# Grouped-query attention stage: centred weights, exponential and gated output kept in PSUM, transposes by DMA

## The chip, the cores and the metric

The kernel runs on one core of a Trainium2 chip. The metric is the device time of one execution in microseconds (us), the median of several runs. One execution was also taken by the hardware profiler; every row below is from it.

## The reference

The reference is a two-layer decoder over 16 sequences of 128 tokens of width 512: a quantised state-space layer, a cross attention, a mixture of experts, then **grouped-query attention**, a latent cross attention and a gated feed-forward part, each added to the residual x. The change touches the grouped-query attention alone:

```
qkv = layernorm(x) @ w_qkv.T                  # 16 query heads, 16 gates, 4 key and 4 value heads, each of 128
q = rope(layernorm(q, w, b)); k = rope(layernorm(k, w, b))
attn = softmax(where(causal, q @ k.T / sqrt(128), -inf))
out = (attn @ v) * sigmoid(gate)              # keys and values shared by 4 query heads
x = x + out @ w_o.T
```

The layernorm of q and k subtracts each head's mean over its 128 elements and divides by its deviation.

## The kernel before

`build` runs the stages one after the other with a barrier between them; `stage_gqa` is the last but two. It works in **units**: 4 sets (one key/value head and its 4 query heads each) by 16 sequences make U = 64 units, and unit i is sequence i % 16 of set i // 16. L = U - NT = 48 is the first unit of the last set.

Each engine has its own list of parts with lags, which `staggered` (L72) runs as a software pipeline: in iteration n an engine does part f for unit n - lag, in the order of the list. The lists set the order of all work, by hand:

```
PE   q(n) wo(n-4) pT_t(n-2) kv(n) gate(n-1) qT_t(n-1) kT_t(n-1) oT_t(n-3) pv(n-2) scores(n-1)
DVE  rotate(n-1) residual(n-4) total(n-2) stats(n) o_low(n-3) recip(n-2) ... shift(n-1) ... normalise(n-2)
ACT  exp(n-2) q_copy(n) tanh(n-2) pT_copy(n-2) kv_copy(n) qT_copy(n-1) kT_copy(n-1) o_high(n-3)
POOL root(n) sines(n) [one piece of the next set's weights]
```

(DVE is VectorE, PE TensorE, ACT ScalarE, POOL GpSimd, SP SyncE.)

- TensorE: `project` multiplies the normalised tokens by the set's weights, each float32 operand as a high and a low bfloat16 piece, so three products (`split_matmul`, L1092 to L1094). q and gate take 12 matmuls of 512 columns, kv 12 of 256, wo (output projection) 12 of 512. `qT_t` (L2118), `kT_t` (L2112), `pT_t` (L2134) and `oT_t` (L2151) are float32 transposes of 128x128 blocks against the identity; `scores` (L2126, L2127) and `pv` (L2143) multiply float32 operands.
- VectorE: `stats` takes mean and variance per head (L2031 to L2043) and subtracts the mean from `raw` in SBUF (L2044); `rotate` multiplies by the cosines (L2049), adds the sines' product (L2052) and scales by the reciprocal deviation (five SCALAR_TENSOR_TENSOR, L2058); `shift` is the row maximum (L2013) and its scaling (L2016); `total` sums the exponentials (L2020); `normalise` divides by the sum and applies the gate (L1999); `o_low` is the low piece of the transposed output (L2004).
- GpSimd: `sines` (L1917, two instructions), `root` (L1922, a power of -1/2), and in iterations 8 to 15 of a set one of 8 pieces of the next set's weights, split into high (L1794) and low (L1796) pieces. `q(i)` waits for all 8 (`wl_ready`).
- SyncE: issues all DMAs of the stage. It loads set g + 1 (L1786, L1788) once set g is split; at unit L it loads operands of the next stage, `w_qk` (L1886) and `w_kckv` (L1887), and when `wo` has done unit L - 1, three more. In the last set the layer norm of the next stage is made per token tile on VectorE (`norm_stats`, `norm`, `norm_low`), and its two bfloat16 pieces are turned by DMA (`dma_start_transpose`, L1895), two a unit.

Ahead of the pipeline, `stage_norm` normalises the 16 token tiles (L1160, L1165) while GpSimd splits the first set's weights.

## Time and profile before

| | us |
|---|---|
| median of 3 runs | 3777.97 (3774.64 to 3778.33) |
| the profiled execution | 3777.46 |
| its span | 3775.5 |
| TensorE busy | 3207.5 (85%) |
| VectorE busy | 2807.9 (74%) |
| ScalarE busy | 1576.7 (42%) |
| GpSimd busy | 1781.6 (47%) |

The 1.96 us between span and time lie outside the instructions. The attention stage takes the stretch from about 1673 us to 2539 us of the span. A busy share of the whole says little here, since each stage has its own limit; the windows and the timeline of the stage are what is to be read.

### The profile page before, as it was taken

To read this page: it belongs to the slowest core of one execution; us is meant where nothing else is said; L and a number is where in the kernel's file an instruction comes from. 1 tells how busy PE (TensorE), PEld (TensorE's weight loads), DVE (VectorE), ACT (ScalarE), POOL (GpSimd) and SP (SyncE) were. 2 spreads that over 40 slices of the span, in tenths; PEclk is the share of its full clock that TensorE was granted. 3 is DMA by queue.
4 is the path that set the end of the run, shared out by engine and by line. 5 is a ranking of instruction groups with operands and counts; after the bars stand their busy time and mean duration, and the time that the engine had idled before them with its cause. 6 is when DMAs were issued, how large, how long until landed. Compare 5 with 4: busy or idle time off the path is not lost. (4 is left out here: it accounts for less than half of the span.)

```text
span 3775.5 us, 62296 instructions
## 1 busy us (share of the span) xinstructions
PE 3207.5 (85%) x17434; PEld 1997.2 (53%) x17434; DVE 2807.9 (74%) x4744; ACT 1576.7 (42%) x2750; POOL 1781.6 (47%) x1188
## 2 busy tenths in 40 slices
PE   2479975699899727669999999978999999979999
PEld 1268852588567514336566665644555555544444
DVE  5779966799777566278879797875887788885555
ACT  3667736677444212124343343434444444432111
POOL 1289941899501026253525253324666666650221
PEclk9689987799899658879999999989999999988999
DMA  3100011000100245220100101011000000000001
GB/s 126 45 1 1 0 45 45 1 1 0 53 23 17 106 145 139 64 82 1 39 0 0 39 0 68 14 31 44 12 11 11 11 11 11 6 20 25 25 25 44
DMA packets 74094, 126.67 MB, mean 34 GB/s; under 512 B 26878, under 2 KB 36590, under 8 KB 71186
## 3 DMA queue, kind: packets, MB, share of 16 engines
q1 hardware_dynamic: 68466, 116.92, 9.1%
q0 software_dynamic: 3920, 8.44, 1.2%
q8 instruction: 48, 0.79, 0.1%
q10 hardware_dynamic: 1616, 0.16, 0.0%
q14 instruction: 44, 0.36, 0.0%
HBM read 100.67 MB, written 20.64 MB: 32 GB/s over the span
## 5 line engine op out<-in xcount | busy, mean ns | idle before, releaser
L739 DVE TENSOR_TENSOR_SCAN X<-wq_in,pair 128x1024 f32<-128x1024 f32 x256 | 562.4, 2265 | 49.5 <-ACT wq_in L704 24.5
L781 POOL TENSOR_TENSOR X<-X,cbc 128x1024 f32<-128x1024 f32 x256 | 539.8, 2136 | 22.7 <-DVE X L739 19.9
L833 PE MATMUL pair<-X,ident_f 128*128 128x256 f32 x2048 | 486.8, 381 | 14.4 <-POOL X L781 14.4
L833 PEld LDWEIGHTS pair<-X,ident_f 128*128 128x128 f32 x2048 | 371.9, 191 | 64.2 <-POOL X L781 19.9
L704 ACT ACTIVATE wq_in<-dt,A 128x508 f32 (+1 forms) x512 | 325.3, 707 | 131.6 <-DVE X L739 131.4
L1092 PE MATMUL pair<-arena 128*128 128x512 bf16 (+1 forms) x960 | 365.0, 380 | 6.5 <-DVE arena L2004 2.3
L1093 PE MATMUL pair<-arena 128*128 128x512 bf16 (+1 forms) x960 | 365.1, 380 | 0.0
L1094 PE MATMUL pair<-arena 128*128 128x512 bf16 (+1 forms) x960 | 364.9, 380 | 0.0
L1922 POOL TENSOR_TENSOR arena<-arena,minus_half 128x5 f32<-128x5 f32 x64 | 103.3, 1614 | 482.5 <-DVE arena L2043 482.5
L2425 POOL TENSOR_TENSOR arena<-arena 128x512 f32<-128x512 f32 x192 | 241.5, 1272 | 152.8 <-DVE arena L2451 152.8
L1092 PE MATMUL pair<-arena,zh 128*128 (+2 forms) x768 | 268.5, 350 | 25.7 <-POOL arena L1796 23.4
L2431 POOL TENSOR_TENSOR arena<-arena 128x512 bf16<-128x512 f32 x192 | 222.3, 1159 | 116.8 <-ACT arena L2398 116.8
L1093 PE MATMUL pair<-arena,zh 128*128 (+2 forms) x768 | 268.7, 350 | 0.0
L1094 PE MATMUL pair<-arena,zl 128*128 (+2 forms) x768 | 268.1, 349 | 0.0
L2451 DVE TENSOR_TENSOR arena<-pair,arena 128x512 f32<-128x512 f32 x384 | 250.7, 682 | 6.3 <-PE pair L1094 4.6
L2460 DVE SCALAR_TENSOR_TENSOR X<-pair,arena,X 128x512 f32 (+1 forms) x256 | 190.5, 746 | 79.6 <-PE pair L1094 78.2
L822 PE MATMUL pair<-b_diag,dtuT 128*128 128x256 bf16 x1024 | 156.9, 277 | 13.7 <-DVE X L739 11.4
L1094 PEld LDWEIGHTS pair<-arena 128*128 128x128 bf16 (+1 forms) x960 | 94.0, 98 | 113.8 <-issue 0.8
L1092 PEld LDWEIGHTS pair<-arena 128*128 128x128 bf16 (+1 forms) x960 | 94.2, 98 | 109.4 <-issue 4.5
L1093 PEld LDWEIGHTS pair<-arena 128*128 128x128 bf16 (+1 forms) x960 | 94.0, 98 | 98.5 <-issue 1.2
L2587 POOL TENSOR_TENSOR ff_wh<-ff_wf,zero 128x1536 bf16<-128x1536 f32 x11 | 30.2, 2748 | 225.2 <-PE pair L1094 225.0
L1092 PE MATMUL pair<-zh,ff_wh 128*128 (+1 forms) x352 | 134.3, 381 | 1.8 <-PEq L1116 1.8
(396 smaller groups left out, 7460.5 us busy)
## 6 DMA issues: line engine op xcount, KB each, us to landing
arena<-in_w_qkv SPq DMA_DIRECT2D x4, 2560.0 KB, 9.0
ff_wf<-in_ff_w SPq DMA_DIRECT2D x11, 768.0 KB, 4.3
cbc<-c_rows SPq DMA_DIRECT2D x8, 1024.0 KB, 8.0
ex_wf<-in_ex_w SPq DMA_DIRECT2D x8, 1024.0 KB, 5.9
arena<-in_w_latent SPq DMA_DIRECT2D x16, 512.0 KB, 3.6
ex_kept<-kept_counts SPq DMA_DIRECT2D x7, 1024.0 KB, 9.3
expert_sums<-moe_zeros SPq DMA_DIRECT2D x1, 4864.0 KB, 15.7
w_in_f<-in_w_in SPq DMA_DIRECT2D x1, 4096.0 KB, 14.2
```

The lines of the kernel that those rows point to most:

```text
L704: ins = act.activation(out[:, :, n, 1:], src[:, :, 1:], ACT.Exp, scale=col(at(c.A, i), nq * SN + n))
L739: dve.tensor_tensor_scan(hst[:, k % RING, :], a, PR[k % 2][:], 0.0, ALU.mult, ALU.add).then_inc(h_ready, 1)
L781: g.tensor_tensor(hst[:, k % RING, :], hst[:, k % RING, :], cbc[:, nq, b0 * SN * P:(b0 + 2) * SN * P], ALU.mult).then_inc(hc_ready, 1)
L822: ins = pe.matmul(out[:, :, hh * HP:(hh + 1) * HP], dtuT[:, s, (b0 + b) * 2 + hh, :], bdiag[:, b0 + b, hh, nq * SN:(nq + 1) * SN, :], star ...
L833: ins = pe.matmul(out, c.ident_f[:], src[:, :, n, :], start=False, stop=(nq == NST // SN - 1 and p == 1 and n == SN - 1))
L1092: pe.matmul(out, lh, rh, start=start, stop=False)
L1093: pe.matmul(out, lh, rl, start=False, stop=False)
L1094: return pe.matmul(out, ll, rh, start=False, stop=stop)
L2425: g.tensor_tensor(A[:, n, :], A[:, n, :], B[:, n, :], ALU.add).then_inc(y_ready, 1)
L2431: g.tensor_tensor(yl[:, s * NQC + n, :], A[:, n, :], yh[:, s * NQC + n, :], ALU.subtract).then_inc(yl_ready, 1)
L2451: ins = dve.tensor_tensor(rows(buf[:, chunk, :]), src, repeated(tab[:, which, chunk, :], 4), ALU.mult)
L2460: dve.scalar_tensor_tensor(xt, b_out[j % 2], at(rsum, i % 4)[:, j:j + 1], xt, ALU.mult, ALU.add).then_inc(x_done, 1)
```

## The change

- **Centring.** A new function `centre` subtracts from the q and k columns of the weights their mean over each head, on VectorE, so that q and k come out centred. It runs 4 times a set (k = 0 to 3): for the first set ahead of the norm loop of `stage_norm`, for set g in iterations 2 to 5 of the set before. The splitting on GpSimd waits for it and moves from iterations 8 to 15 to 6 to 13. `stats` loses the mean (two small instructions) and the subtraction; `cosines`, taken out of `rotate`, reads the product in PSUM, in two instructions (512 and 128 elements).
- **PSUM.** `exp` and `normalise` write in place in PSUM. Scores have two banks. High pieces of the probabilities and of the gated output are copied from there by ScalarE (`p_high`, `o_high`), low pieces are made by VectorE (`p_low`, `o_low`), and v too is split (`v_low`).
- **Transposes.** `pT_t`, `oT_t` and `pT_copy` go. SyncE issues a pair of transposing DMAs for the probabilities and a pair for the output of each unit (`turn_p`, `turn_o`), and `pv` becomes 12 bfloat16 matmuls of 128 columns. `pv` and `normalise` are one iteration later, `residual` and the parts behind it too.
- **SyncE's queue** is one hand-written sequence: the weight loads, the next stage's loads and all transposes stand in it in order.

```diff
+        wmean = place([P, H5])
+        wm_steps, centred = sem("w_mean_steps"), sem("w_centred")
+
+        def centre(dve, g, k):
+            cols = wf[:, k * QKV:k * QKV + H5 * DH1].rearrange("p (h n) -> p h n", h=H5)
+            n = (g * KD + k) * 2
+            dve.wait_ge(w_in, (g + 1) * 32)
+            wait(dve, centred, g * KD + k)
+            dve.tensor_reduce(wmean, cols, AX.X, ALU.add).then_inc(wm_steps, 1)
+            dve.wait_ge(wm_steps, n + 1)
+            dve.tensor_scalar(wmean, wmean, 1.0 / DH1, None, ALU.mult).then_inc(wm_steps, 1)
+            dve.wait_ge(wm_steps, n + 2)
+            dve.tensor_tensor(cols, cols, spread(wmean, DH1), ALU.subtract).then_inc(centred, 1)
...
-                g.wait_ge(w_in, 32)
+                g.wait_ge(centred, KD)
                 for j in range(PIECES):
                     split_piece(g, 0, j, 0, lambda ap: ap[:, j * NPC:(j + 1) * NPC])
 
-            stage_norm(c, "n3", zh, zl, early_sync=first_loads, early_gpsimd=prepare, z=zr)
+            def centre_first(dve):
+                for k in range(KD):
+                    centre(dve, 0, k)
+
+            stage_norm(c, "n3", zh, zl, early_sync=first_loads, early_gpsimd=prepare, early_vector=centre_first, z=zr)
...
+                def turn_p(i):
+                    sp.wait_ge(pl_ready, i + 1)
+                    wait(sp, pv_ps, i - 1)
+                    for src, dst in ((ph, pTh), (pl, pTl)):
+                        sp.dma_start_transpose(dst[:, i % 2], src).then_inc(p_turned[i % 2], 16)
+
+                def turn_o(i):
+                    sp.wait_ge(ol_ready, i + 1)
+                    wait(sp, wo_ps, i)
+                    for src, dst in ((oh, oTh), (ol, oTl)):
+                        sp.dma_start_transpose(dst, src).then_inc(o_turned[i % 2], 16)
+
+                def turn_z(t):
                     sp.wait_ge(nl_ready, t + 1)
                     for j, ap in enumerate((zh, zl)):
                         sp.dma_start_transpose(ap[:, :, t * P:(t + 1) * P], zp[:, t % 2 * 2 + j, :]).then_inc(turned[t % 2], 16)
+
+                for n in range(U + 9):
+                    if n % NT == 0 and n // NT + 1 < SETS:
+                        sp.wait_ge(wl_ready, (n // NT + 1) * PIECES)
+                        load_set(sp, n // NT + 1)
+                    if n == L:
+                        sp.wait_ge(wl_ready, SETS * PIECES)
+                        sp.dma_start(e["wqk"], d["w_qk"].rearrange("r (a h) n -> a r h n", a=2)).then_inc(first_l["wqk"], 16)
+                        sp.dma_start(e["wk"], d["w_kckv"].rearrange("h k d -> k h d")).then_inc(first_l["wk"], 16)
+                    if n == L + 5:
+                        sp.wait_ge(wo_ps, L)
+                        sp.dma_start(e["kv"], d["ctx"].rearrange("b t d -> t b d")).then_inc(first_l["kv"], 16)
+                        sp.dma_start(e["tab"], d["rope_kv"]).then_inc(first_l["tab"], 16)
+                        sp.dma_start(e["wo"], d["w_lo"][0:WO_RING * P].rearrange("(h k) n -> k h n", k=P)).then_inc(first_l["wo"], 16)
+                    if 0 <= n - 2 < U:
+                        turn_p(n - 2)
+                    if 0 <= n - 3 < U:
+                        turn_o(n - 3)
+                    if n >= L + 9:
+                        turn_z(n - L - 9)
...
-                    g.wait_ge(w_in, (s + 1) * 32)
+                    g.wait_ge(centred, (s + 1) * KD)
...
-                    g.wait_ge(xc_ready, i + 1)
+                    g.wait_ge(rk, i + 1)
...
+                def splitting(s):
+                    return lambda i: (s - 1) * NT + SPLIT <= i < (s - 1) * NT + SPLIT + PIECES
+
+                staggered(g, U, [(0, sines), (0, root), (6, norm_root, last_set(6))]
+                          + [(0, next_weights(s), splitting(s)) for s in range(1, SETS)],
...
-                        act.activation(ex[:, s, hh], b_s[:, hh], ACT.Exp, bias=nmx[:, s, h:h + 1], scale=scale).then_inc(exp_ready, 1)
-
-                def pT_copy(i, s):
-                    act.wait_ge(pT_ps, i + 1)
-                    wait(act, pv_ps, i)
-                    act.activation(pT[:], b_pT, ACT.Copy).then_inc(pT_ready, 1)
+                        act.activation(b_s[s][:, hh], b_s[s][:, hh], ACT.Exp, bias=nmx[:, s, h:h + 1], scale=scale).then_inc(exp_ready, 1)
+
+                def p_high(i, s):
+                    act.wait_ge(exp_ready, (i + 1) * HS)
+                    wait(act, p_turned[1 - s], (i + 1) // 2 * 32)
+                    act.activation(ph, b_s[s], ACT.Copy).then_inc(ph_ready, 1)
 
                 def o_high(i, s):
-                    act.wait_ge(oT_ps, i + 1)
-                    wait(act, wo_ps, i)
-                    act.activation(oh[:], b_out, ACT.Copy).then_inc(oh_ready, 1)
+                    act.wait_ge(go, (i + 1) * HS)
+                    wait(act, o_turned[1 - s], (i + 1) // 2 * 32)
+                    act.activation(oh, b_o, ACT.Copy).then_inc(oh_ready, 1)
...
-                staggered(act, U, [(2, exp), (0, q_copy), (2, tanh), (2, pT_copy), (0, kv_copy), (1, qT_copy), (1, kT_copy),
-                                   (3, o_high), (6, norm_high, last_set(6))], peel=4, cuts=NCUTS)
+                staggered(act, U, [(2, exp), (2, p_high), (0, q_copy), (0, kv_copy), (3, o_high), (1, qT_copy), (1, kT_copy),
+                                   (1, tanh), (7, norm_high, last_set(7))], peel=4, cuts=NCUTS)
...
-                        dve.scalar_tensor_tensor(o[:, hh], b_o[:, hh], at(rsum, i % 4)[:, h:h + 1], at(th, i % 4)[:, hh],
+                        dve.scalar_tensor_tensor(b_o[:, hh], b_o[:, hh], at(rsum, i % 4)[:, h:h + 1], th[:, s, hh],
                                                  ALU.mult, ALU.mult).then_inc(go, 1)
 
                 def o_low(i, s):
                     dve.wait_ge(oh_ready, i + 1)
-                    dve.tensor_tensor(ol[:], b_out, oh[:], ALU.subtract).then_inc(ol_ready, 1)
+                    dve.tensor_tensor(ol, b_o, oh, ALU.subtract).then_inc(ol_ready, 1)
+
+                def p_low(i, s):
+                    dve.wait_ge(ph_ready, i + 1)
+                    dve.tensor_tensor(pl, b_s[s], ph, ALU.subtract).then_inc(pl_ready, 1)
+
+                def v_low(i, s):
+                    dve.wait_ge(v_ready, i + 1)
+                    dve.tensor_tensor(at(vl, i % 4), b_kv[:, DH1:2 * DH1], at(vh, i % 4), ALU.subtract).then_inc(vl_ready, 1)
...
-                    m2, dm, vv, mu = (sv[:, s, j, 0:H5] for j in range(4))
-                    dve.tensor_tensor(m2, e[:, :, 1], od[:, :, 1], ALU.add).then_inc(vs, 1)
+                    dm, vv = sv[:, s, 1, 0:H5], sv[:, s, 2, 0:H5]
                     dve.tensor_tensor(dm, e[:, :, 1], od[:, :, 1], ALU.subtract).then_inc(vs, 1)
                     dve.tensor_tensor(vv, e[:, :, 2], od[:, :, 2], ALU.add).then_inc(vs, 1)
-                    dve.wait_ge(vs, b + 8)
-                    dve.tensor_scalar(mu, m2, 0.5, None, ALU.mult).then_inc(vs, 1)
+                    dve.wait_ge(vs, b + 7)
                     dve.tensor_tensor(dm, dm, dm, ALU.mult).then_inc(vs, 1)
                     dve.tensor_scalar(vv, vv, 1.0 / DH1, QEPS, ALU.mult, ALU.add).then_inc(vs, 1)
-                    dve.wait_ge(vs, b + 11)
+                    dve.wait_ge(vs, b + 9)
                     dve.scalar_tensor_tensor(vv, dm, 0.25, vv, ALU.mult, ALU.add).then_inc(var_ready, 1)
-                    dve.tensor_tensor(heads(raw[:, s, :], H5), heads(raw[:, s, :], H5), spread(mu, DH1), ALU.subtract).then_inc(xc_ready, 1)
+
+                def cosines(i, s):
+                    dve.wait_ge(rq, i + 1)
+                    wait(dve, rot_ready, i * H5)
+                    dve.tensor_tensor(rc[:, 0:512], b_q, flat(WC[:, 0:HS, :]), ALU.mult).then_inc(rc_ready, 1)
+                    dve.wait_ge(v_ready, i + 1)
+                    dve.tensor_tensor(rc[:, 512:], b_kv[:, 0:DH1], WC[:, HS, :], ALU.mult).then_inc(rc_ready, 1)
 
                 def rotate(i, s):
-                    dve.wait_ge(xc_ready, i + 1)
-                    wait(dve, rot_ready, i * H5)
-                    dve.tensor_tensor(rc[:], raw[:, s, :], flat(WC[:]), ALU.mult).then_inc(rc_ready, 1)
-                    dve.wait_ge(rc_ready, i + 1)
+                    dve.wait_ge(rc_ready, (i + 1) * 2)
...
-                staggered(dve, U, [(1, rotate), (4, residual), (2, total), (0, stats), (3, o_low), (2, recip), (7, norm_low, last_set(7)),
-                                   (1, shift), (6, norm, last_set(6)), (5, norm_stats, last_set(5)), (2, normalise)],
-                          peel=4, cuts=NCUTS)
+                def next_centre(g):
+                    return lambda i, s: centre(dve, g, i - (g - 1) * NT - 2)
+
+                def centring(g):
+                    return lambda i: (g - 1) * NT + 2 <= i < (g - 1) * NT + 2 + KD
+
+                staggered(dve, U, [(2, shift), (1, rotate), (5, residual), (2, total), (2, p_low), (2, recip), (3, normalise),
+                                   (0, cosines), (3, o_low), (0, v_low), (0, stats), (8, norm_low, last_set(8)),
+                                   (7, norm, last_set(7)), (6, norm_stats, last_set(6))]
+                          + [(0, next_centre(g), centring(g)) for g in range(1, SETS)],
...
+                def pv(i, s):
+                    pe.wait_ge(p_turned[s], (i // 2 + 1) * 32)
+                    pe.wait_ge(vl_ready, i + 1)
+                    wait(pe, ol_ready, i)
                     for h in range(HS):
                         hh = slice(h * P, (h + 1) * P)
-                        ins = pe.transpose(b_pT[:, hh], ex[:, s, hh], c.ident_f[:])
-                    ins.then_inc(pT_ps, 1)
-
-                def pv(i, s):
-                    pe.wait_ge(pT_ready, i + 1)
-                    pe.wait_ge(v_ready, i + 1)
-                    wait(pe, go, i * HS)
-                    for h in range(HS):
-                        hh = slice(h * P, (h + 1) * P)
-                        ins = pe.matmul(b_o[:, hh], pT[:, hh], at(v, i % 4), start=True, stop=True)
+                        ins = split_matmul(pe, b_o[:, hh], (pTh[:, s, h, :], pTl[:, s, h, :]), (at(vh, i % 4), at(vl, i % 4)), True, True)
                     ins.then_inc(pv_ps, 1)
 
-                def oT_t(i, s):
-                    pe.wait_ge(go, (i + 1) * HS)
+                def wo(i, s):
+                    pe.wait_ge(o_turned[s], (i // 2 + 1) * 32)
                     wait(pe, x_done, i)
                     for h in range(HS):
-                        hh = slice(h * P, (h + 1) * P)
-                        ins = pe.transpose(b_out[:, hh], o[:, hh], c.ident_f[:])
-                    ins.then_inc(oT_ps, 1)
-
-                def wo(i, s):
-                    pe.wait_ge(ol_ready, i + 1)
-                    for h in range(HS):
-                        hh = slice(h * P, (h + 1) * P)
-                        ins = split_matmul(pe, b_out, (oh[:, hh], ol[:, hh]),
+                        ins = split_matmul(pe, b_out, (oTh[:, h, :], oTl[:, h, :]),
                                            tuple(setw(w, i)[:, NW1 + h * D:NW1 + (h + 1) * D] for w in (wh, wl)), h == 0, h == HS - 1)
                     ins.then_inc(wo_ps, 1)
 
-                staggered(pe, U, [(0, q), (4, wo), (2, pT_t), (0, kv), (1, gate), (1, qT_t), (1, kT_t), (3, oT_t), (2, pv),
-                                  (1, scores)], peel=4)
+                staggered(pe, U, [(0, q), (0, kv), (3, pv), (1, gate), (1, qT_t), (1, kT_t), (4, wo), (1, scores)], peel=4)
```

The order of SyncE's own queue around unit L, before (its line numbers, `arena` is the buffer that all of the stage's tiles are carved from):

```order
106 L1786 DMA arena<-in_w_qkv 128x4x1280
107 L1788 DMA arena<-in_w_o 128x4x512
108 L1886 DMA arena<-in_w_qk 128x1x4096
109 L1887 DMA arena<-in_w_kckv 128x16x128
110 L1889 DMA arena<-in_ctx 128x16x128
111 L1890 DMA arena<-in_rope_kv 128x256
112 L1891 DMA arena<-in_w_lo 128x8x512
113 L1895 DMA_TRANSPOSE zh<-arena 128x4x128
```

And in the changed kernel, where L1909 is `turn_p` and L1915 `turn_o`:

```order
196 L1909 DMA_TRANSPOSE arena<-arena 128x4x128 x2
197 L1915 DMA_TRANSPOSE arena<-arena 128x4x128 x2
198 L1928 DMA arena<-in_w_qk 128x1x4096
199 L1929 DMA arena<-in_w_kckv 128x16x128
200 L1909 DMA_TRANSPOSE arena<-arena 128x4x128 x2
201 L1915 DMA_TRANSPOSE arena<-arena 128x4x128 x2
202 L1909 DMA_TRANSPOSE arena<-arena 128x4x128 x2
203 L1915 DMA_TRANSPOSE arena<-arena 128x4x128 x2
```

The loads of w_qk and w_kckv, which had no transpose behind them for eight units, now stand right ahead of the pair of `turn_p` for unit 46.

VectorE's order within one iteration before:

```order
990 L2013 TENSOR_REDUCE arena<-pair 128x4
991 L2016 TENSOR_SCALAR arena<-arena 128x4
992 L1999 SCALAR_TENSOR_TENSOR arena<-pair,arena 128x128 x4
993 L2049 TENSOR_TENSOR arena<-arena 128x640
994 L2052 TENSOR_TENSOR arena<-arena 128x640
995 L2058 SCALAR_TENSOR_TENSOR arena<-arena 128x128 x5
996 L2009 TENSOR_TENSOR X<-X,pair 128x512
997 L2020 TENSOR_REDUCE arena<-arena 128x4
998 L2031 BN_STATS arena<-arena 128x6 x5
```

And in the changed kernel, from the end of `stats` (L2096) on:

```order
954 L2096 SCALAR_TENSOR_TENSOR arena<-arena 128x5
955 L2068 TENSOR_REDUCE arena<-pair 128x4
956 L2071 TENSOR_SCALAR arena<-arena 128x4
957 L2108 TENSOR_TENSOR arena<-arena 128x640
958 L2114 SCALAR_TENSOR_TENSOR arena<-arena 128x128 x5
959 L2064 TENSOR_TENSOR X<-X,pair 128x512
960 L2075 TENSOR_REDUCE arena<-pair 128x4
```

`shift` and `rotate` (L2108, L2114) now follow `stats` at once; before, o_low, recip, shift and normalise stood between `stats` and `rotate`, and the subtraction L2044.

## Rows read from the trace of the kernel before

**Rows 1.** Windows of the stage: us, busy (instructions) by engine, clock, DMA share, GB/s

```profile
1880.00:1980.00 100.00, 100.00 (x626) 64.50 (x624) 76.48 (x241) 41.23 (x104) 28.21 (x24) 1.00 0.00 0
2380.00:2480.00 100.00, 100.00 (x621) 63.71 (x620) 92.58 (x276) 43.10 (x112) 33.16 (x32) 1.00 0.09 19
```

**Rows 2.** Timeline, GpSimd, root: start us, us, [idle before]; units 8, 15, 16, 24, 54, 63

```profile
1769.20 1.68 POOL L1922 TENSOR_TENSOR arena<-arena,minus_half 128x5 f32<-128x5 f32 x1 [8.88 <-DVE arena L2043]
...
1860.64 1.60 POOL L1922 TENSOR_TENSOR arena<-arena,minus_half 128x5 f32<-128x5 f32 x1 [5.36 <-DVE arena L2043]
...
1880.62 1.58 POOL L1922 TENSOR_TENSOR arena<-arena,minus_half 128x5 f32<-128x5 f32 x1 [12.39 <-DVE arena L2043]
...
1980.62 1.59 POOL L1922 TENSOR_TENSOR arena<-arena,minus_half 128x5 f32<-128x5 f32 x1 [8.99 <-DVE arena L2043]
...
2378.79 1.70 POOL L1922 TENSOR_TENSOR arena<-arena,minus_half 128x5 f32<-128x5 f32 x1 [6.70 <-DVE arena L2043]
...
2494.42 1.61 POOL L1922 TENSOR_TENSOR arena<-arena,minus_half 128x5 f32<-128x5 f32 x1 [7.03 <-DVE arena L2043]
```

**Rows 3.** Timeline, TensorE, within one iteration

```profile
1901.20 0.60 PE L2134 MATMUL pair<-ident_f,arena 128*128 128x128 f32 x4
...
1906.09 0.60 PE L2151 MATMUL pair<-ident_f,arena 128*128 128x128 f32 x4
1906.53 1.06 PE L2143 MATMUL pair<-arena 128*128 x8
1907.42 0.28 PE L2126 MATMUL pair<-arena 128*128 128x128 f32 x1
```

**Rows 4.** Timeline, TensorE, first stage: bfloat16 matmuls of 128 columns

```profile
714.88 1.06 PE L802 MATMUL pair<-ident_b,dtu_pieces 128*128 128x128 bf16 x16
```

**Rows 5.** Groups of VectorE, 1880 to 1980 us: names, shapes, count, busy us, mean ns

```profile
L2058 DVE SCALAR_TENSOR_TENSOR arena<-arena 128x128 f32<-128x128 f32 x40 | 11.2, 347 | 0.7
...
L2044 DVE TENSOR_TENSOR arena<-arena 128x640 f32<-128x640 f32 x8 | 6.6, 819 | 0.0
...
L2004 DVE TENSOR_TENSOR arena<-pair,arena 128x512 bf16<-128x512 f32 x8 | 5.5, 692 | 10.4 <-ACT arena L1979 10.4
```

**Rows 6.** Timeline, GpSimd and VectorE, an iteration with a piece of weights

```profile
2023.70 1.68 POOL L1794 TENSOR_TENSOR arena<-arena,zero 128x896 f32 x1
2023.76 2.31 DVE L2049 TENSOR_TENSOR arena<-arena 128x640 f32<-128x640 f32 x1
...
2025.57 2.25 POOL L1796 TENSOR_TENSOR arena<-arena  x1 [0.19 <-POOL arena L1794]
...
2026.19 2.30 DVE L2052 TENSOR_TENSOR arena<-arena 128x640 f32<-128x640 f32 x1
```

**Rows 7.** Timeline ahead of the stage: a small SCALAR_TENSOR_TENSOR beside a GpSimd instruction

```profile
1636.22 1.53 POOL L1828 TENSOR_TENSOR arena<-arena 128x640 f32<-128x640 f32 x1
1636.37 1.41 DVE L193 SCALAR_TENSOR_TENSOR ln_var<-ln_var 128x16 f32<-128x16 f32 x1
```

**Rows 8.** Source line L193: its instructions, ns min/median/max

```profile
L193 DVE SCALAR_TENSOR_TENSOR ln_var<-ln_var x6: 168/174/1409, 56.1 to 3391.7; 128x16 f32<-128x16 f32 x4, 128x8 f32<-128x8 f32 x2
```

**Rows 9.** Timeline of SyncE's queue, end of the stage

```profile
2534.94 1.24 SPq L1895 DMA_TRANSPOSE zh<-arena  x1
2536.22 1.27 SPq L1895 DMA_TRANSPOSE zl<-arena  x1
```

**Rows 10.** DMA issues by line: engine, count, KB, median us to landing

```profile
zl<-arena SPq DMA_TRANSPOSE x16, 2.5
...
arena<-in_w_kckv SPq DMA_DIRECT2D x1, 0.5 KB, 45.4
```

**Rows 11.** Timeline of SyncE's queue, unit L

```profile
2291.52 0.66 SPq L1886 DMA_DIRECT2D arena<-in_w_qk  x1
2292.76 0.79 SPq L1887 DMA_DIRECT2D arena<-in_w_kckv  x1
```

**Rows 12.** Windows behind those issues, columns as in rows 1

```profile
2295.00:2300.00 5.00, 5.00 (x23) 2.34 (x21) 0.15 (x1) 1.72 (x3) 0.00 (x0) 0.82 0.70 217
...
2305.00:2310.00 5.00, 5.00 (x32) 3.12 (x31) 3.48 (x9) 2.18 (x8) 2.40 (x3) 1.00 0.13 56
```

**Rows 13.** DMA issues, 1620 to 1645 us

```profile
arena<-in_w_o SPq DMA_DIRECT2D x1, 1024.0 KB, 11.8
```

**Rows 14.** Windows, the first 4 us behind a stall of TensorE

```profile
1868.00:1872.00 4.00, 3.42 (x9) 1.30 (x10) 2.31 (x6) 0.00 (x0) 0.23 (x1) 0.50 0.63 192
```

**Rows 15.** Timeline, VectorE, start of the norm loop ahead of the stage

```profile
1638.35 3.90 DVE L1160 TENSOR_SCALAR arena<-X,ln_mean,ln_rstd 128x512 f32<-128x512 f32 x2
```

More of the change, by code:

```diff
@@ L1772, in sem @@
         return c.sem("g1_" + s)
-    b_q, b_kv, b_g, b_qT, b_s, b_pT, b_o, b_out = (bank(c, b) for b in range(8))
+    b_q, b_kv, b_g, b_qT, b_s0, b_s1, b_o, b_out = (bank(c, b) for b in range(8))
+    b_s = (b_s0, b_s1)
     with ExitStack() as keep:
@@ L1935, in q_copy @@
                     act.wait_ge(q_ps, i + 1)
[L1936 removed]
+                    wait(act, var_ready, i - 1)
                     wait(act, rs_sin, (i - 1) * 2)
```

92 lines of the change are left out of this document (40 added, 52 removed).

## The prediction

> **What bounds the kernel now.** I read the windows of the stage first, then GpSimd's timeline, whose `root` marks each unit once, then TensorE's and VectorE's timelines inside one unit. In a plain stretch TensorE is busy 100% at full clock and VectorE 76% [rows 1]: the stage is TensorE's. The distances of `root` give four kinds of unit [rows 2]. Units 16 to 24 take 12.50 us each (1880.62 to 1980.62). Units 8 to 15, in which GpSimd splits weights, take 91.44 / 7 = 13.06. The step to the next set takes 19.98, since q waits for the last piece. Units 54 to 63, in which VectorE also makes the next stage's norm, take 115.63 / 9 = 12.85, with VectorE at 93% [rows 1]. So the stretch from unit 8 to unit 16 of a set costs 91.4 + 20.0, about 111.5.
>
> **What holds VectorE beside a split** decides this case. An instruction that takes 0.82 alone (L2044 and its like [rows 5]) takes 2.3 here, twice [rows 6]: the first starts at 2023.76, GpSimd's L1794 ends at 2025.38, and the first ends 0.69 later at 2026.07; the second starts at 2026.19, GpSimd's L1796 ends at 2027.82, the second ends 0.67 later. VectorE waits for GpSimd's instruction to end, does its own data, and GpSimd's next waits meanwhile: one instruction each in turn. It holds for small SCALAR_TENSOR_TENSOR too: L193, with 16 elements, takes 1.41 and ends with GpSimd's instruction [rows 7]; its median is 0.17 [rows 8]. Those that read a tensor in PSUM keep their length.
>
> **TensorE's part.** Removed: pT_t and oT_t, four transposes each, 0.44 (1906.09 to 1906.53, both have the same 0.60 from first to last [rows 3]), and the float32 pv, 0.89 (to 1907.42). Together 1.77. Added: 12 bfloat16 matmuls of 128 columns. Sixteen such, each with its weights, run from first start to last end in 1.06 [rows 4]; less one length of 0.22, that is 15 steps of 0.056, so 12 cost 0.67. A plain unit becomes 12.50 - 1.77 + 0.67 = **11.40**.
>
> **VectorE's part.** Busy now 76.48 / 8 = 9.56 a unit [rows 1]. Away go L2044 and L2049 (0.82 each) and two small ones (0.17 each): 1.98. In come p_low and the cosines of q, from PSUM, 0.69 each as L2004 [rows 5], and two of 128 elements, at most 0.35 each as L2058: 2.08. It stays at about 9.6, under 11.40, so plain units are still TensorE's. ScalarE has 41% and one copy for one copy; exp and normalise now write PSUM, of which no row shows a price; nearest are the same instructions writing SBUF, so nothing, and up to 0.3 a unit in the range.
>
> **Centring** takes per k a reduction (0.82), a small one (0.17), a subtraction as L2044 (0.82) and two waits: 2.0. Added to 9.6 it makes 11.6, just over TensorE's.
>
> **Split units.** This is where I expect the loss. Before, o_low, shift and normalise stood between `stats` and the rotation, the five L2058 ran when GpSimd was done, and only two instructions were held. Now `shift` (0.9) and `rotate` follow `stats` at once. Counting from the end of `stats`: root runs 0.1 to 1.7 and L1794 starts; the sum L2108 runs 1.0 to 1.8; the first of the five L2114 waits for L1794 to end at 3.45; L1796 takes 3.6 to 5.5, the second follows at 5.7. The raw k of the next unit has been there since about 3.7 (exp 1.1, p_high and two copies behind shift), because `sines` now waits for it alone and not for a subtraction at the end of `stats`, so two more GpSimd instructions of 1.0 come at once, each between two of L2114. The fifth ends at about 8.1 instead of 3.2. So VectorE needs 9.6 + 4.9 = **14.5** a unit, for 8 units: 116, against 111.5 before, although q no longer waits (the pieces are ready two iterations sooner). Bounds: one hold of 1.5 gives 11.1, so TensorE's 11.4; all held, 14.6; I take the upper since rows 6 and 7 both show it. The Trainium skill (GPSIMD Engine Reference, Specifications) says that GpSimd shares SBUF interfaces with VectorE and contends with its instructions that have two SBUF inputs; L2108 and L2114 have two, so by that rule they are all held and the sum is the one above; were only the long ones held, it would be that of the second rival.
>
> **The last set's norm** no longer meets `sines` (they start with k, not behind `stats`): its TENSOR_SCALAR and L2016 lose about 0.65 a unit, 12.85 to 12.2.
>
> **The transposes.** A pair is issued in 2.5 and lands 2.5 behind the issue [rows 9, 10], so 3.8 behind its data. In an iteration from the start of q: p_low is done at 5.5, the pair lands at 9.3, pv needs it 3.9 into the next, at 15.3. The output's pair waits for wo to free its tile (10.3), lands at 14.1 and is needed at 19. Four transposes take 5.0 of the queue's 11.4. Hidden, with 5 to spare. The Trainium skill (VectorE: DVE Perf Modes, The three transpose paths) gives a DMA transpose of one 128x128 block 1309 ns against 390 on TensorE and advises TensorE. By it the 16 blocks of a unit would need 21 us, 9.6 more than the unit, and the time would be near 4400; rows 9 show four blocks every 1.27, so that case has only a part of rival 4's chance.
>
> **What stands ahead of them in the queue** is not hidden. w_qk and w_kckv are issued at 2291.52 and 2292.76 [rows 11]; the second lands 45.4 later [rows 10], at 2338.2, although the burst was over in some 6 us and from then on the DMA engines are busy 0.13, two of sixteen, at 56 GB/s [rows 12]: the small remainder waits its turn behind w_qk on those two. Transposes use the same queue, so the pair of unit 46, issued 4 us after, must wait too. Issue at 1.6 into iteration 48, end 46.7 later, pair in 2.5 more: 50.8, needed at 15.3: TensorE stands for 35.5 us. Behind a stall the granted clock is 0.50 (1.2 GHz) for 4 us [rows 14], and part way for some more: 2.5. **38.** The weights of a set land 12.3 after issue (0.5 + 11.8 [rows 13]); a pair behind them comes at 16, not 15.3: 1 us, three such loads, 3.
>
> **Start and end.** The norm loop starts at 1638.35 [rows 15], when the weights have just landed. Now 4 centrings of 2.0 come first, and GpSimd's splitting behind them: +8. In the drain two pairs of DMAs replace transposes and a copy, lag +1: +4.
>
> **The sum** (intervals between `root` of units 0 and 63; the first four, in which the pipeline fills, unchanged):
>
> - plain: 26 before, 18 stay, 18 x -1.10 = -20
> - centring, sets 1 and 2: 8 x (11.6 - 12.5) = -7
> - split: 3 x (116 - 111.5) = +13
> - norm: 9 x -0.65 = -6
> - start +8, w_qk +38, other loads +3, drain +4
>
> Together +33, on the profiled execution's own 3777.46 (0.5 under the median): **3810 us**.
>
> **The rivals.**
>
> 1. *The queue lets transposes pass w_qk.* For: no row shows a transpose behind a load. Against: rows 10 and 12. Then 3810 - 38 = 3772, no change.
> 2. *Fewer holds* (the other side). If the five L2114 are quick enough to pass between two GpSimd instructions, two holds are left, 3.4, and a split unit is 13.0: 24 units gain 1.5 each, 3810 - 36 = 3774. With one hold and part of a second (2.4) it is 12.0: 3810 - 60 = 3750, faster. For: the gap of 0.19 ahead of L1796 [rows 6] nearly lets two through. Against: rows 7. It is the faster one below 12.8 us per split unit.
> 3. *Both*, 3736 or less: faster.
> 4. *More than I see*: PSUM writes dearer, transposes slow under load (each us beyond the slack costs 60): above 3825.
>
> **The numbers.** Forecast 3810, with 13.3 to 14.6 per split unit and the stall: 0.50, its own range 3780 to 3825. Rival 1: 0.10. Rival 2 at two holds 0.17, below that 0.10. Rival 3: 0.06. Rival 4: 0.07. About 0.2% (7.5 us) is what a measurement can tell from no change, so the bounds are 3770.4 and 3785.5. Faster: rival 3, rival 2 below two holds, and 0.10 of the cases near 3773: 0.26. Same: the rest of rivals 1 and 2 and the low end of the forecast: 0.22. Slower: 0.52. Leaving out rival 3, rival 4 and some of rival 2, the range is 3746 to 3825.
>
> **What would show it.** In the profile after: `root` 11.4 apart in plain units and near 14.5 in split ones, with the five L2114 taking some 6 us there and 1.4 elsewhere; no wait of TensorE for L1796 within the stage; one wait of some 35 us for a transposing DMA at unit 46. Split units at 12 would refute the holds, no such wait the queue; plain units above 12 would refute TensorE as their bound.

## The result, and the profile after

The changed kernel takes 3792.05 us (median, 3791.04 to 3796.74) against 3777.14 before: ratio 1.0042, 95% interval 1.0032 to 1.0052. It is slower, as forecast, but by 15 us and not by 33: 0.4%, small, with an interval that is clear of no change. The profiled execution has a span of 3791.9 us, 16.4 over the span before.

Marks of `root`, as in [rows 2], from GpSimd's timeline of the changed kernel (L1969): units 0, 16, 22, 30, 31, 32, 48, 49, 54 and 63.

```profile
1686.91 1.74 POOL L1969 TENSOR_TENSOR arena<-arena,minus_half 128x5 f32<-128x5 f32 x1 [0.66 <-DVE arena L2096]
...
1877.10 1.17 POOL L1969 TENSOR_TENSOR arena<-arena,minus_half 128x5 f32<-128x5 f32 x1 [3.55 <-DVE arena L2096]
...
1945.55 1.17 POOL L1969 TENSOR_TENSOR arena<-arena,minus_half 128x5 f32<-128x5 f32 x1 [3.55 <-DVE arena L2096]
...
2058.99 1.18 POOL L1969 TENSOR_TENSOR arena<-arena,minus_half 128x5 f32<-128x5 f32 x1 [7.15 <-DVE arena L2096]
...
2068.38 1.17 POOL L1969 TENSOR_TENSOR arena<-arena,minus_half 128x5 f32<-128x5 f32 x1 [3.81 <-DVE arena L2096]
...
2079.61 1.17 POOL L1969 TENSOR_TENSOR arena<-arena,minus_half 128x5 f32<-128x5 f32 x1 [3.56 <-DVE arena L2096]
...
2282.08 1.17 POOL L1969 TENSOR_TENSOR arena<-arena,minus_half 128x5 f32<-128x5 f32 x1 [3.56 <-DVE arena L2096]
...
2328.01 1.17 POOL L1969 TENSOR_TENSOR arena<-arena,minus_half 128x5 f32<-128x5 f32 x1 [3.20 <-DVE arena L2096]
...
2387.70 1.17 POOL L1969 TENSOR_TENSOR arena<-arena,minus_half 128x5 f32<-128x5 f32 x1 [3.12 <-DVE arena L2096]
...
2500.86 1.47 POOL L1969 TENSOR_TENSOR arena<-arena,minus_half 128x5 f32<-128x5 f32 x1 [3.20 <-DVE arena L2096]
```

The last transpose of the stage is issued at 2553.09. Cut at the same marks as the prediction's sum (the marks before are 1680.27, 2303.88, 2378.79, 2494.42 and 2536.22; 2303.88, unit 48, is from the same timeline as [rows 2]):

| stretch | before | after | measured | forecast |
|---|---|---|---|---|
| start, to root of unit 0 | 1680.27 | 1686.91 | +6.6 | +8 |
| units 0 to 48 | 623.61 | 595.17 | -28.4 | -4 (12 x -1.10, -7, +13, loads +3) |
| units 48 to 54 | 74.91 | 105.62 | +30.7 | +31.4 (6 x -1.10, +38) |
| units 54 to 63 | 115.63 | 113.16 | -2.5 | -6 |
| unit 63 to the last transpose | 41.80 | 52.23 | +10.4 | +4 |

One line carries the miss: units 0 to 48, 24 us less than forecast. Units 54 to 63 and the drain go the other way and hide 10 us of it. Unit 49 comes 45.93 after unit 48. In the chain around it (SyncE's queue, ScalarE and TensorE in the timeline of the changed kernel, 2277 to 2322 us):

```profile
2277.43 41.67 SPq L1909 DMA_TRANSPOSE arena<-arena  x2
...
2321.51 0.60 ACT L2022 ACTIVATE arena<-pair 128x512 bf16<-128x512 f32 x1 [35.75 <-DMA arena<-arena]
2321.68 0.28 PE L1092 MATMUL pair<-arena 128*128 x1 [34.20 <-DMA arena<-arena]
```

TensorE stood for 34.2 us (forecast 35.5) for the pair of unit 46, issued behind w_qk. The windows there (columns as in [rows 1]) show two of sixteen DMA engines at work and a granted clock that falls to half, to 1.2 GHz, while TensorE is idle:

```profile
2290.00:2295.00 5.00, 0.00 (x0) 0.00 (x0) 0.00 (x0) 0.00 (x0) 0.00 (x0) 0.76 0.12 52
2295.00:2300.00 5.00, 0.00 (x0) 0.00 (x0) 0.00 (x0) 0.00 (x0) 0.00 (x0) 0.50 0.12 52
```

The holds are there too. One split unit, GpSimd and VectorE in the timeline of the changed kernel:

```profile
1989.30 1.68 POOL L1810 TENSOR_TENSOR arena<-arena,zero 128x896 f32 x1
1989.32 2.34 DVE L2108 TENSOR_TENSOR arena<-arena 128x640 f32<-128x640 f32 x1
...
1991.16 2.24 POOL L1812 TENSOR_TENSOR arena<-arena  x1 [0.19 <-POOL arena L1810]
...
1991.80 4.29 DVE L2114 SCALAR_TENSOR_TENSOR arena<-arena 128x128 f32<-128x128 f32 x5
1993.36 2.05 POOL L1964 TENSOR_TENSOR arena<-arena 128x320 f32<-128x320 f32 x2
```

L2108 ends 0.68 after L1810, then the five L2114 take 4.29 beside L1812 and the two sines; in the next unit L2108 is free (0.82) and L2114 takes 5.82. Either way the six take 6.6, 4.4 more than the 2.2 that they take alone (the forecast had 4.9). And VectorE is the bound there, TensorE is not (windows, columns as in [rows 1]: units with a centring, then units with a piece):

```profile
1890.00:1940.00 50.00, 50.00 (x332) 30.91 (x330) 47.56 (x142) 23.04 (x60) 12.53 (x12) 1.00 0.24 47
2010.00:2060.00 50.00, 42.66 (x257) 24.29 (x258) 48.06 (x115) 17.49 (x45) 22.25 (x16) 1.00 0.21 42
```

### The profile page after: what moved, and what is told of

It is laid out like the page before. It is cut to its first block and busy times, and to the rows that moved or that the text cites. A ratio compares the mean times of both kernels' runs of the same rounds, so it can differ in the third digit from the quotient of the medians.

```text
span 3791.9 us, 62105 instructions
## 1 busy us (share of the span) xinstructions
PE 3143.6 (83%) x17178; PEld 1926.6 (51%) x17178; DVE 2841.7 (75%) x4792; ACT 1575.2 (42%) x2750; POOL 1759.0 (46%) x1188
## 5 line engine op out<-in xcount | busy, mean ns | idle before, releaser
L833 PE MATMUL pair<-X,ident_f 128*128 128x256 f32 x2048 | 488.1, 381 | 14.4 <-POOL X L781 14.4
L1092 PE MATMUL pair<-arena 128*128 (+2 forms) x1216 | 413.1, 347 | 56.4 <-DMA arena<-arena 49.2
L1093 PE MATMUL pair<-arena 128*128 (+2 forms) x1216 | 412.6, 347 | 0.0
L1094 PE MATMUL pair<-arena 128*128 (+2 forms) x1216 | 412.3, 347 | 0.0
L1964 POOL TENSOR_TENSOR arena<-arena 128x320 f32<-128x320 f32 x128 | 128.1, 1021 | 221.6 <-ACT arena L1993 221.6
L1969 POOL TENSOR_TENSOR arena<-arena,minus_half 128x5 f32<-128x5 f32 x64 | 78.2, 1223 | 291.8 <-DVE arena L2096 291.8
L1092 PEld LDWEIGHTS pair<-arena 128*128 128x128 bf16 (+1 forms) x1216 | 119.6, 98 | 159.7 <-issue 47.2
L2114 DVE SCALAR_TENSOR_TENSOR arena<-arena 128x128 f32<-128x128 f32 x320 | 176.3, 616 | 5.7 <-POOL arena L1969 1.2
L1094 PEld LDWEIGHTS pair<-arena 128*128 128x128 bf16 (+1 forms) x1216 | 119.7, 98 | 111.9 <-issue 1.9
L1093 PEld LDWEIGHTS pair<-arena 128*128 128x128 bf16 (+1 forms) x1216 | 119.6, 98 | 93.5 <-issue 1.4
```

Of the source, the lines that this page charges most:

```text
L833: ins = pe.matmul(out, c.ident_f[:], src[:, :, n, :], start=False, stop=(nq == NST // SN - 1 and p == 1 and n == SN - 1))
L1092: pe.matmul(out, lh, rh, start=start, stop=False)
L1093: pe.matmul(out, lh, rl, start=False, stop=False)
L1094: return pe.matmul(out, ll, rh, start=False, stop=stop)
L2114: dve.scalar_tensor_tensor(rot[:, s, hh], rc[:, hh], rstd[:, s, h:h + 1], RB[:, h, :], ALU.mult, ALU.add).then_inc(rot_ready, 1)
```

## The experiments

Eleven kernels. Their ratios are to the kernel before, run on the same chip as each of them; its medians there were 3776.9 to 3777.6.

### The piece of weights ahead of root

```diff
-                staggered(g, U, [(0, sines), (0, root), (6, norm_root, last_set(6))]
-                          + [(0, next_weights(s), splitting(s)) for s in range(1, SETS)],
+                staggered(g, U, [(0, sines)] + [(0, next_weights(s), splitting(s)) for s in range(1, SETS)]
+                          + [(0, root), (6, norm_root, last_set(6))],
```

> The changed kernel with GpSimd's parts in the order sines, piece of weights, root (instead of sines, root, piece). The pieces then run after the sines, in the 7 us in which GpSimd idles and VectorE works on PSUM tensors, and no longer beside shift and rotate. Theory (each split unit is long because VectorE's L2108 and L2114 are held by the pieces): the five L2114 of a split unit take 1.4 to 2.5 instead of 4.3 to 5.8, split units fall from 14.2 to 11.3 to 11.7, 24 units x 2.7 = -65, less 3 x 1.9 that was caught up anyway: about 3732 (3722 to 3745). Rival (a split unit is long for its own work, wherever it stands: the pieces hold other instructions of VectorE, or delay root): split units stay above 13 and the time within 15 of 3792.

Measured: 3737.48 us, ratio 0.9895 (0.9878 to 0.9911): 54.6 less than the changed kernel. GpSimd and VectorE in its timeline, a split unit:

```profile
1959.96 1.98 POOL L1964 TENSOR_TENSOR arena<-arena 128x320 f32<-128x320 f32 x2 [3.70 <-ACT arena L1993]
1961.88 1.69 POOL L1810 TENSOR_TENSOR arena<-arena,zero 128x896 f32 x1
1962.58 0.68 DVE L2051 TENSOR_TENSOR arena<-pair,arena 128x512 bf16<-128x512 f32 x1
1963.76 1.89 POOL L1812 TENSOR_TENSOR arena<-arena  x1 [0.19 <-POOL arena L1810]
1964.46 1.22 DVE L2090 TENSOR_TENSOR arena<-arena 128x5 f32<-128x5 f32 x1
1966.40 1.18 POOL L1969 TENSOR_TENSOR arena<-arena,minus_half 128x5 f32<-128x5 f32 x1 [0.75 <-DVE arena L2096]
...
1968.12 0.82 DVE L2108 TENSOR_TENSOR arena<-arena 128x640 f32<-128x640 f32 x1
1969.09 1.40 DVE L2114 SCALAR_TENSOR_TENSOR arena<-arena 128x128 f32<-128x128 f32 x5
```

Every instruction is still there, but L2108 and L2114 are back at 0.82 and 1.40. Units 16 to 32 take 182.45 instead of 202.5, 11.40 each. The holds were the cost of the split units. In its new place a piece runs beside VectorE's work on PSUM, which keeps its length (L2051, 0.68). It still holds one small instruction of `stats` whose operands lie in SBUF (L2090, 1.22 for 0.17), and the unit is no longer for it.

### The high piece by ScalarE

```diff
-                    split_piece(g, s, j, slot, lambda ap: at(ap.rearrange("p (j n) -> p j n", j=PIECES), j))
...
+                    g.wait_ge(wh_ready, s * PIECES + j + 1)
+                    g.tensor_tensor(dst(wl), at(wf[:].rearrange("p (j n) -> p j n", j=PIECES), j), dst(wh), ALU.subtract).then_inc(wl_ready, 1)
...
+                        act.activation(out, src, ACT.Copy).then_inc(wh_ready, 1)
```

> The changed kernel with the high pieces of sets 1 to 3 copied by ScalarE, so that behind root GpSimd runs one instruction of a piece (the low one) and not two; the order of its parts is as in the changed kernel. Theory (each GpSimd instruction holds one of VectorE in turn): L2108 is held by the low piece, L2114 by the sines alone; the five L2114 take 2 to 3.5 instead of 4.3 to 5.8, a split unit 12.9 instead of 14.2: 3761 (3750 to 3772). Rival (VectorE is slowed by the pieces' traffic in bytes, wherever they are made, or ScalarE's copy delays exp): over 3780.

Measured: 3746.60 us, ratio 0.9915 (0.9898 to 0.9931), 45 less than the changed kernel where 31 was expected, and below the range. Both engines in its timeline, in the third split unit of the second set and in the sixth:

```profile
1956.65 1.88 POOL L1959 TENSOR_TENSOR arena<-arena  x1
1957.30 1.26 DVE L2085 TENSOR_SCALAR arena<-arena 128x4 f32<-128x4 f32 x1
1958.47 0.81 DVE L2122 TENSOR_TENSOR arena<-arena 128x640 f32<-128x640 f32 x1
1959.32 1.40 DVE L2128 SCALAR_TENSOR_TENSOR arena<-arena 128x128 f32<-128x128 f32 x5
...
1991.64 1.89 POOL L1959 TENSOR_TENSOR arena<-arena  x1
1991.70 2.51 DVE L2122 TENSOR_TENSOR arena<-arena 128x640 f32<-128x640 f32 x1
1994.35 2.89 DVE L2128 SCALAR_TENSOR_TENSOR arena<-arena 128x128 f32<-128x128 f32 x5
```

The theory had the one instruction of a piece (L1959) hold L2122 (L2108 of the changed kernel) in every split unit. The trace shows a hold of the rotation in 6 of the 24, the last three of the second and of the third set, which take 13.2, 12.4 and 13.3. In the other 18 L1959 meets only L2085, the small scaling in `shift`. L2122 and the five L2128 are free there (0.81 and 1.40), and the unit takes 11.5 to 11.8. In the second set the hold of L2085 grows from unit to unit, 0.68, 0.86, 1.26, 1.45 and 1.85 for 0.17, and then L2122 is the one that is held. So this kernel does not halve the holds: in most units one short instruction misses the rotation, and what a piece costs depends on which instruction of VectorE it meets.

### w_qk in two halves of 64 partitions

```diff
-                        sp.dma_start(e["wqk"], d["w_qk"].rearrange("r (a h) n -> a r h n", a=2)).then_inc(first_l["wqk"], 16)
+                        for a in range(2):
+                            sp.dma_start(e["wqk"][a * 64:(a + 1) * 64], d["w_qk"][:, a * 8:(a + 1) * 8, :]).then_inc(first_l["wqk"], 16)
```

> The changed kernel with the load of w_qk issued as two DMAs of 64 partitions each, instead of one whose outer dimension has 2 entries. Theory (unit 46's transposes stand behind a load that only two DMA engines carry): spread over 16 engines, 3 MB at 200 GB/s and more take some 14 us, the transposes land near 17 to 20 into an iteration that needs them at 15, the wait of 34.2 falls to 2 to 6 and the time to about 3761 (3755 to 3766). Rival (transposes wait or crawl beside any load): a wait of over 20 stays, the time is over 3778.

Measured: 3762.41 us, ratio 0.9962 (0.9948 to 0.9977). The halves land 10.0 us after issue, w_kckv 14.4 instead of 45.5, TensorE's wait is 3.6 instead of 34.2, and units 49 and 50 come 15.3 and 13.9 after the ones before them (waits of TensorE, 2270 to 2345 us: in total, times, longest):

```profile
PE pair L1092 <- DMA arena<-arena: 3.6, 1, 3.6
```

### w_qk on another queue

```diff
-                        sp.dma_start(e["wqk"], d["w_qk"].rearrange("r (a h) n -> a r h n", a=2)).then_inc(first_l["wqk"], 16)
...
+                    act.dma_start(latent_early(c)["wqk"], d["w_qk"].rearrange("r (a h) n -> a r h n", a=2)).then_inc(first_l["wqk"], 16)
```

> The changed kernel with the load of w_qk as it is (one DMA, two DMA engines), but issued by ScalarE on its own queue at the start of iteration 48. Theory (the transposes wait for their turn behind it in SyncE's queue): they no longer do, the stall falls from 34.2 to 0 to 6 and the time to 3757 to 3764. Rival (the two DMA engines are themselves full, whatever queue feeds them, and each transpose has a share on those engines): a wait of over 15 stays, over 3772.

Measured: 3791.05 us, ratio 1.0039 (1.0024 to 1.0055): the same time as the changed kernel, and my theory falls. Its trace, the timeline of the queues and of ScalarE, and TensorE's wait:

```profile
2270.36 1.16 ACTq L2036 DMA_DIRECT2D arena<-in_w_qk  x1
2271.66 2.50 SPq L1915 DMA_TRANSPOSE arena<-arena  x2
...
2274.62 0.82 SPq L1928 DMA_DIRECT2D arena<-in_w_kckv  x1
2277.95 37.56 SPq L1909 DMA_TRANSPOSE arena<-arena  x2
...
2313.66 0.60 ACT L2026 ACTIVATE arena<-pair 128x512 bf16<-128x512 f32 x1 [36.59 <-DMA arena<-arena]
```

```profile
PE pair L1092 <- DMA arena<-arena: 33.4, 1, 33.4
```

w_kckv, still on SyncE's queue and now with nothing ahead of it but transposes, lands 42.4 after its issue (45.5 in the changed kernel). That alone would leave a way out, since the pair at 2277.95 still stands behind w_kckv. The pair at 2271.66 closes it: it is `turn_o` of unit 44, issued ahead of w_kckv, with only transposes ahead of it in its queue. `o_high` (L2026), which needs that pair done, waits 36.59 for it, until 2313.66. So the order in the queue is not needed for the stall. What the two experiments on w_qk leave is the two DMA engines that carry it. The Trainium skill (DMA: Bandwidth & Descriptors, Issuing engines are not separate DMA queues) says that DMAs of all issuing engines run on the same 16 DMA engines and that a second issuer saves only issue time; the 33.4 agree. How a load on two of the sixteen keeps a whole transpose from ending stays open.

### Centring left out

```diff
-            dve.tensor_reduce(wmean, cols, AX.X, ALU.add).then_inc(wm_steps, 1)
-            dve.wait_ge(wm_steps, n + 1)
-            dve.tensor_scalar(wmean, wmean, 1.0 / DH1, None, ALU.mult).then_inc(wm_steps, 1)
-            dve.wait_ge(wm_steps, n + 2)
-            dve.tensor_tensor(cols, cols, spread(wmean, DH1), ALU.subtract).then_inc(centred, 1)
+            dve.tensor_scalar(wmean, cols[:, :, 0], 1.0 / DH1, None, ALU.mult).then_inc(centred, 1)
```

> The changed kernel without the reduction and subtraction of the centring (the weights stay uncentred, so q and k keep their means; one small instruction stands for each centring). Theory (centring costs only ahead of the stage, its work in the sets is hidden behind TensorE): root of unit 0 comes 6.5 sooner, the rest is unchanged: 3785 (3783 to 3787). Rival (the centrings lengthen units 2 to 5 and 18 to 21 too, or holds there): under 3781.

Measured: 3786.83 us, 5.2 under the changed kernel. Root of unit 0 is at 1679.79 instead of 1686.91; in the other kernels that start as the changed one does it lies between 1685.6 and 1690.0, so one trace gives it to some 2 us. Units 16 to 22 take 68.5 with or without centring. Its cost is the start alone.

### The start, in stages

```diff
-                g.wait_ge(centred, KD)
                 for j in range(PIECES):
+                    g.wait_ge(centred, min(KD, -(-(j + 1) * NPC // QKV)))
```

The base here is the kernel with four edits that is told of further down, at 3691.28 us.

> The kernel with piece first, halves, turn_z first and loads behind, with GpSimd's first-set pieces waiting only for the centrings that they need (the first for one, not for all four), so that they start 6 us sooner, beside the other centrings. Theory (the start's +6.6 is the four centrings ahead of the norm loop on VectorE and nothing of GpSimd): VectorE's norm loop starts at the same time or up to 1 to 4 later, since its subtractions are held by the pieces; no gain: 3690 to 3695. Rival (GpSimd's 8 pieces set the start of the stage): up to 6 sooner, 3685 to 3688.

Measured: 3698.10 us, ratio 0.9791 (0.9775 to 0.9808), 6.8 more than its base and above the range of the theory. VectorE at the start of that kernel:

```profile
1643.32 2.26 DVE L1799 TENSOR_TENSOR arena<-arena 128x640 f32<-128x640 f32 x1
...
1647.38 2.26 DVE L1799 TENSOR_TENSOR arena<-arena 128x640 f32<-128x640 f32 x1
1649.56 2.10 DVE L1162 TENSOR_SCALAR arena<-X,ln_mean,ln_rstd 128x512 f32<-128x512 f32 x1
```

The centring's subtraction is held beside the pieces (2.26, free 0.82), and the norm loop (L1162) begins 5.3 later than in its base (1644.28), and root of unit 0 comes 5.4 later: the same holds in another place. The rival, in which the start gets shorter, did not come.

### turn_z ahead of the other transposes

```diff
+                    if n >= L + 9:
+                        turn_z(n - L - 9)
                     if 0 <= n - 2 < U:
                         turn_p(n - 2)
                     if 0 <= n - 3 < U:
                         turn_o(n - 3)
-                    if n >= L + 9:
-                        turn_z(n - L - 9)
```

> The changed kernel with turn_z (the next stage's transposes) ahead of turn_p and turn_o in SyncE's sequence of an iteration. In its trace ScalarE's norm_high waits up to 5.9 for a transpose of zl, which stands behind turn_o, and exp waits behind norm_high. Theory (this queue order is why the end of the stage lost 10 and not 4, and why units 54 to 63 gained 2.5 and not 6): norm_high's wait falls under 1, the drain gets 4 to 6 shorter, the norm units 0 to 4: 3784 (3779 to 3788). Rival (the drain waits for the transposes of the probabilities and the output themselves, each pair 3.8 on the path): within 3 of 3792.

Measured: 3780.08 us, ratio 1.0008 (0.9998 to 1.0017), 12 less than the changed kernel. ScalarE's wait for a transpose of zl, 2390 to 2530 us, in the changed kernel and in this one:

```profile
ACT arena L2033 <- DMA zl<-arena: 45.5, 8, 7.2
```

```profile
ACT arena L2033 <- DMA zl<-arena: 10.6, 2, 8.0
```

The units from 57 on take 11.5 and 12.2 in turn instead of 12.56 and 12.88 (and one of 14.87), and from unit 63 to the last transpose it is 45.8 instead of 52.2: +4.0 on the kernel before, which is the +4 that I had given the drain.

### The kernel before, its pieces two iterations sooner

```diff
+        SPLIT = 6
...
-                    return lambda i, par: piece(s, i - (s - 1) * NT - PIECES, s % 2)
+                    return lambda i, par: piece(s, i - (s - 1) * NT - SPLIT, s % 2)
```

(and the same in the condition and the cuts)

> The kernel before with one part of the change alone: the pieces of weights are split in iterations 6 to 13 of a set instead of 8 to 15. Theory: q of the next set no longer waits for the last piece, the step of 19.98 becomes 12.5 to 13.1 in each of three sets, -21: 3756 (3752 to 3762). Rival (the units after the pieces lose as much elsewhere, or the weights' memory is not free so early): within 5 of 3777.

Measured: 3746.28 us, ratio 0.9913 (0.9896 to 0.9929): -31 where -21 was expected. GpSimd's timeline, the last two pieces' units and those behind them:

```profile
2037.62 1.60 POOL L1923 TENSOR_TENSOR arena<-arena,minus_half 128x5 f32<-128x5 f32 x1 [5.36 <-DVE arena L2044]
...
2050.71 1.59 POOL L1923 TENSOR_TENSOR arena<-arena,minus_half 128x5 f32<-128x5 f32 x1 [5.48 <-DVE arena L2044]
...
2060.67 1.59 POOL L1923 TENSOR_TENSOR arena<-arena,minus_half 128x5 f32<-128x5 f32 x1 [6.43 <-DVE arena L2044]
...
2072.75 1.58 POOL L1923 TENSOR_TENSOR arena<-arena,minus_half 128x5 f32<-128x5 f32 x1 [8.55 <-DVE arena L2044]
```

The step of 19.98 is gone, and the two units behind the pieces take 9.96 and 12.08, not 12.5: 3.0 of what the pieces cost comes back. In a set that is 7.5 + 3.0, less 0.6 for one more long interval: 9.9, as the marks of units 16 and 32 show (201.8 for 211.6), and 30 in three sets. This one part of the change is 46 us faster by itself than the whole of it.

### All together

The piece ahead of root, and w_qk in two halves:

> The piece ahead of root (first experiment) and w_qk in two halves (second) together. Theory (two separate losses in different stretches): they add, 3737.5 - 29.6 = 3708 (3703 to 3713), under the kernel before. Rival (one cover is shared, for instance the stall gave GpSimd or VectorE time to catch up): under half of the second gain is left, over 3722.

Measured: 3705.77 us, ratio 0.9815 (0.98 to 0.983). 3737.48 - 29.6 is 3707.8: they add.

With turn_z first as well, and the loads of a set and of w_qk and w_kckv issued behind the transposes of their iteration:

> Piece ahead of root, w_qk in halves, turn_z first, and all loads of the stage's queue behind the transposes of their iteration instead of ahead of them. Theory: the 3708 of the two first changes together, less 8 of turn_z, less 6 for the 29.2 that units 48 and 49 still took against 22.6 with w_qk in halves ahead of the transposes: 3694 (3688 to 3700). Rival (with the loads behind, the pair of the next iteration waits as long): no gain over the others, 3700 or more.

Measured: 3691.28 us, ratio 0.978 (0.9767 to 0.9793). The gain on the last one is 14.5, of which turn_z by itself had 12. The term for the loads gave nothing: units 48 to 54 take 75.4 (74.5 in the kernel with two edits), the second and third of them 15.64 and 13.91, with a wait of 3.6. For that term the rival held, so the time met the forecast without this part of its reason.

The same loads in four parts, in iterations 48 to 51:

```diff
+                    if L <= n < L + 4:
+                        r = n - L
...
+                        for a in range(2):
+                            sp.dma_start(e["wqk"][a * 64:(a + 1) * 64, 2 * r:2 * r + 2, :],
+                                         d["w_qk"][:, a * 8 + 2 * r:a * 8 + 2 * r + 2, :]).then_inc(first_l["wqk"], 16)
+                        sp.dma_start(e["wk"][:, 4 * r:4 * r + 4, :], d["w_kckv"][4 * r:4 * r + 4].rearrange("h k d -> k h d")).then_inc(first_l["wk"], 16)
```

> The previous kernel (piece first, halves, turn_z first, loads behind the transposes) with w_qk and w_kckv loaded in four parts, in iterations 48 to 51, 0.75 MB each behind the transposes. Theory (units 49 and 50 still took 15.6 and 13.9 because 3 MB hold all DMA engines for 12 us): a part takes 3 to 4 us of them, hidden by the transposes' slack of 5, units 48 to 54 take 11.2 to 11.8: 3691.3 - 6.5 = 3685 (3683 to 3688). Rival (the delay is a fixed one, each load that is under way delays the transposes by about as much): units 48 to 52 share the same 7, or more: 3690 or above.

Measured: 3688.08 us (3685.08 to 3690.04), ratio 0.976 (0.9743 to 0.9776). Units 48 to 54 take 69.0 instead of 75.4 and TensorE's longest wait for a transpose there is 0.6, so the stretch gained 6.3; the medians differ by 3.2, with ranges that overlap, and part of it is not to be seen in the time. It is the fastest kernel of the study, 89 us under the one before.

## Why the prediction was right or wrong

**Right in direction, wrong in size.** The step that failed is the term "split: 3 x (116 - 111.5) = +13". The 24 split units took 337.5 and not 348, so the term is +3; with the unit behind each set of them, which I had counted as plain, it is -3. What was wrong in it is the price of a split unit (VectorE's 14.5, taken as TensorE's too) and the assumption that what does not stand in the list of units stays as it was. Between units 0 and 48 I had -4, measured -28.4. What it consists of, interval by interval:

- Eight split units: 110.6 in the first set, 113.4 in each of the others, 14.06 on average and not 14.5: -10.5.
- The unit behind them takes 9.4, not 11.40: 3 x -2.0 = -6. `root` marks VectorE. TensorE's side is seen in ScalarE's copy of q (timeline of the changed kernel, units 30 to 32):

```profile
2047.50 0.59 ACT L1988 ACTIVATE arena<-pair 128x512 f32<-128x512 f32 x1
...
2061.50 0.59 ACT L1988 ACTIVATE arena<-pair 128x512 f32<-128x512 f32 x1
...
2072.53 0.59 ACT L1988 ACTIVATE arena<-pair 128x512 f32<-128x512 f32 x1
```

  In the stretch `root` comes 11.5 behind this copy (2047.50 to 2058.99), behind it 6.9 (2061.50 to 2068.38). VectorE falls 4.6 behind TensorE before TensorE waits, and makes it up in its slack. So a stretch of 8 slow units costs TensorE less than 8 times their excess. The kernel before has the same reserve, but spent it in the step of 19.98, where q waited for the last piece; the experiment on it shows it freed, 3.0 a set.
- The first four intervals, taken as unchanged, sum to 36.44 instead of 38.93: -2.5.
- The loads of the sets: no unit behind them is longer, 0 instead of +3.
- Centring units take 11.5 (45.92 for four) and not 11.6: -1. The rest, about 1, is plain units at 11.3 instead of 11.40.

**The direction** was in part luck: the 10 us by which units 54 to 63 and the drain came out dearer than forecast have nothing to do with the holds. Without them the changed kernel would have been some 5 us slower (an estimate, 15 less 10), less than the 7.5 that I had called the least that can be told from no change.

**The holds** were right as a mechanism: the experiment that only moved the pieces took 54.6 us off. Which instruction is held alternates from unit to unit, and the holds of a unit are 4.4 and not 4.9. The rival with fewer holds, 13.0 or 12.0 a unit, is refuted by 14.06.

**The stall** at w_qk was right in place and size (34.2 for 35.5), but not in its reason. I had the transposes wait for their turn in SyncE's queue. From another queue the load did the same, even to a pair that had only transposes ahead of it; spread over sixteen DMA engines it left a wait of 3.6. That the load sits on two engines is what matters. The size was right all the same, since by either reason the wait ends when w_qk has landed. Rival 1, in which there is no stall, did not come.

**Units 54 to 63** gained 2.5 and not 6, and **the drain** lost 10.4 and not 4. I had costed the transposes of p and o on the path to TensorE, but not what they do to the ones that stand behind them in the queue: norm_high waits for those of zl, and exp stands behind norm_high on ScalarE. With turn_z first the time fell by 12 us: the drain came to the +4 that I had, and units 54 to 63 to -9.5, more than the -6.

**The start**: +6.6 for +8, to some 2 us, from the four centrings alone, as the kernel without them shows (-7.1 at root of unit 0).

**Plain units**: 11.3 for 11.40, TensorE busy 100%, and VectorE at 95% even where it centres; rival 4 (dearer PSUM writes, slow transposes) is refuted, and so is a unit of 21 us by the price of one transposed block: 16 blocks a unit are hidden in 11.3. That the transposes themselves cost nothing in plain units was not tried by itself.

## What to carry to other kernels

A GpSimd instruction can cost what the VectorE instruction beside it loses: look at which of VectorE's parts read SBUF, and put GpSimd's free work beside those that read PSUM; the order of one list was worth 55 us. Before transposing DMAs are put into a pipeline, look for every load of the same stretch: a load whose outer dimension is 2 kept them from ending for its whole length here, on whichever queue it was, and what is moved ahead of a transpose delays those that wait behind it. A stretch in which a second engine is slower costs its excess less the lead that it may lose first, so price it at the marks of the engine that bounds the kernel.
